# Four row groups in the first step, next heads in its tail, and constant matmuls on TensorE

**Profiler page.** One profiled execution on the slowest core, in us unless ns is written; L12 is line 12 of the kernel. 1 busy time (PEld: TensorE's weight loads), 2 busy tenths in 40 slices (PEclk: granted clock), 3 DMA queues, 4 the chain that ended last, 5 costly groups with the idle time before them and its releaser, 6 DMA issues.

```text
span 1379.0 us, 23336 instructions
## 1 busy us (share of the span) xinstructions
PE 1323.3 (96%) x7632; PEld 1084.9 (79%) x7632; DVE 906.1 (66%) x2494; ACT 584.3 (42%) x1229; POOL 406.0 (29%) x385
## 2 busy tenths in 40 slices
PE   6878879999999999999999999999999999999998
PEld 5667768888778778878778787887778887778898
DVE  5666785777667776777657776767667776653433
ACT  5544534544255434544254543455245542531111
POOL 2166652233123222323222232232222331221111
PEclk9999999999999999999999999999999999999999
DMA  7778858878597867869488775878589774852353
GB/s 272 239 232 278 282 187 219 219 166 193 153 232 180 190 167 189 205 157 218 127 223 211 184 181 153 224 174 200 137 203 218 168 197 147 194 136 92 103 204 137
DMA packets 272006, 261.62 MB, mean 190 GB/s; under 512 B 183312, under 2 KB 214032, under 8 KB 271888
## 3 DMA queue, kind: packets, MB, share of 16 engines
q1 hardware_dynamic: 243472, 223.94, 62.1%
q10 hardware_dynamic: 28416, 36.20, 9.7%
HBM read 150.99 MB, written 20.97 MB: 125 GB/s over the span
## 4 chain that ended last, share of the span: by engine, by line
PE 84%; DVE 5%; DMA 3%; issue 3%; POOL 2%; ACTq 1%; ACT 1%; SPq 0%; DVEq 0%; POOLq 0%
PE up_ps L760 24%; PE down_ps L739 23%; PE gate_ps L760 23%; PE pv_ps L694 5%; PE score_ps L665 4%; PE turn_ps L638 2%; DMA stacks<-split 2%; PE score_ps L659 1%; ACTq L410 1%; PE pt_ps L676 1%; POOL gu_lo L1177 1%; DVE x_pairs L932 1%; DMA x_in<-x_dram 1%; DVE y_in L848 1%; DVE x_in L822 0%
## 5 line engine op out<-in xcount | busy, mean ns | idle before, releaser
L1171 POOL TENSOR_TENSOR h_lo<-h_full,h_hi 128x512 fp32r<-128x512 f32 (+1 forms) x144 | 171.7, 1193 | 527.1 <-ACT h_hi L1089 526.9
L1013 ACT ACTIVATE probs<-probs,neg_max 128x128 f32<-128x128 f32 (+1 forms) x512 | 208.8, 449 | 178.2 <-DVE neg_max L862 173.2
L1089 ACT ACTIVATE h_hi<-h_full 128x512 fp32r<-128x512 f32 (+1 forms) x144 | 84.2, 585 | 343.2 <-DVE h_full L922 342.7
L932 DVE TENSOR_TENSOR x_pairs<-x_pairs,down_ps 128x512 f32<-128x512 f32 x249 | 170.0, 684 | 78.5 <-PE down_ps L739 77.7
L862 DVE CUSTOM_DVE_ANT_0 probs<-score_ps,mask 128x128 f32<-128x128 f32 (+1 forms) x512 | 162.1, 354 | 89.0 <-PE score_ps L665 79.8
L760 PE MATMUL up_ps<-yt_hi,gu_lo 128*128 128x512 f32 (+1 forms) x576 | 219.2, 381 | 0.0
L760 PE MATMUL gate_ps<-yt_hi,gu_lo 128*128 128x512 f32 (+1 forms) x576 | 218.2, 379 | 0.0
L760 PE MATMUL gate_ps<-yt_hi,gu_hi 128*128 128x512 f32 (+1 forms) x576 | 215.9, 375 | 1.8 <-POOL gu_lo L1177 0.7
L760 PE MATMUL up_ps<-yt_hi,gu_hi 128*128 128x512 f32 (+1 forms) x576 | 213.8, 371 | 0.0
L760 PE MATMUL gate_ps<-yt_lo,gu_hi 128*128 128x512 f32 (+1 forms) x576 | 213.5, 371 | 0.0
L760 PE MATMUL up_ps<-yt_lo,gu_hi 128*128 128x512 f32 (+1 forms) x576 | 213.3, 370 | 0.0
(11 more groups left out here) (93 smaller groups left out, 1977.1 us busy)
## 6 DMA issues: line engine op xcount, KB each, us to landing
gu_lo<-gu_lo_dram SPq DMA_DIRECT2D x128, 512.0 KB, 4.5
dn_lo<-dn_lo_dram SPq DMA_DIRECT2D x64, 512.0 KB, 3.9
stacks<-split SPq DMA_DIRECT2D x360, 64.0 KB, 2.7
stacks<-split ACTq DMA_DIRECT2D x360, 64.0 KB, 3.2
x_in<-x_dram SPq DMA_DIRECT2D x16, 512.0 KB, 4.2
ctx_in<-ctx_dram SPq DMA_DIRECT2D x16, 512.0 KB, 5.8
gu_lo_dram<-gu_lo SPq DMA_DIRECT2D x16, 512.0 KB, 3.3
out_dram<-x_pairs SPq DMA_DIRECT2D x32, 256.0 KB, 4.5
```

The costliest lines, as they stand in the source:

```text
L932: dve.tensor_tensor(x, x, down_bank(k, tile, step)[:], ALU.add).then_inc(down_free, 1)
L1013: act.activation(p, p, ACT.Exp, bias=neg_max[:, t % 2, tile:tile + 1], scale=-1.0).then_inc(exp_done, 1)
L1089: act.activation(h_hi[:, j % per, columns(step)], h_full[:, j % 2, columns(step)], ACT.Copy).then_inc(h_hi_done, 1)
L1171: pool.tensor_tensor(h_lo[:, j % per, columns(step)], h_full[:, j % 2, columns(step)], h_hi[:, j % per, columns(step)].bitcast(F32), ALU.s ...
```

**Timings so far.**

| what | value |
|---|---|
| time of the profiled execution | 1380.88 us |
| span in the profile | 1379.0 us |
| granted clock, mean | 0.996 |
| PE busy | 1323.3 us (96%) |
| PEld busy | 1084.9 us (79%) |
| DVE busy | 906.1 us (66%) |
| ACT busy | 584.3 us (42%) |
| POOL busy | 406.0 us (29%) |
| DMA, mean over the span | 190 GB/s |

**Computes.**

```python
def attend(q, k, v):                      # per head, S = 256, one chunk
    scores = einsum('bhqd,bhkd->bhqk', q, k) * 32 ** -0.5
    scores = where(key_index > query_index, -inf, scores)
    return einsum('bhqk,bhkd->bhqd', softmax(scores), v)

x = x + attend(layernorm(x), ctx, ctx)
y = layernorm(x)
x = x + einsum('bsh,dh->bsd', silu(y @ w_gate.T) * (y @ w_up.T), w_down)
```

**Patch.** In the first step the scores of four heads are issued together, one head in each group of 32 rows of TensorE and each into a PSUM bank of its own (`group_scores`). The first four ticks of the second step's attention (`OVERLAP = 4`) run inside the first step's tail, so that `SECOND` starts at its tick 4, and its feed-forward matmuls go 15 to a tick where there were 13. The tail has its own, earlier places for the norm, and its own banks for the transposed `y`. The odd weight pieces are rounded by GpSimd, not VectorE. The order in which the pieces are read is changed, so that the three whose low parts are made first still lie in their buffers and are not loaded again. `keep_busy`, a 512-column bfloat16 matmul on constants, runs 14 times ahead of the first transposes and twice in each of the first step's 16 head ticks. The semaphore of the transposes is split in two (`turned` and `y_turned`, and so on).

```diff
-MM_TICK = {4: 15, 2: 13}
+MM_TICK = {4: 15, 2: 15}
+OVERLAP = 4
+WARM_FIRST = 14
+WARM_PARTS = (0, 2)
...
-LO_MADE = (34, 2)
+GU_LO_MADE, DN_LO_MADE, LO_KEPT = (32, 1), (35, 2), 34
+
+def ticks_of(step):
+    if step is FIRST:
+        return range(HEADS, H_PAIR + OVERLAP)
+    return range(OVERLAP if step is SECOND else 0, TICKS)
...
+TAIL_FIRST = Tail({(34, 1): (2, 3)}, {(34, 1): 1}, {(34, 2): 2, (35, 0): 3}, {(35, 0): 2, (35, 1): 3},
+                  {(35, 0): 2, (35, 2): 3})
...
+        first_y_ps = (None, None, *down_ps)
+        first_score_ps = (gate_ps, up_ps, *down_ps)
...
+        made_early = {18: 0, 19: h_tiles, W_BUFFERS * 4 - 1: 1}
+        others = [n for n in range(pieces) if n not in made_early.values()]
+        order_read = [made_early[n] if n in made_early else others.pop(0) for n in range(pieces)]
...
+            def keep_busy():
+                pe.matmul(score_ps[:], ident[:].bitcast(BF16)[:, 0:P], mask[:].bitcast(BF16), start=True, stop=True)
...
+            def group_scores(i, g):
+                pe.wait_ge(turn_lo_done, fills(i, g) + 1)
+                if heads(i, 4 * g):
+                    pe.wait_ge(masked, 2 * heads(i, 4 * g))
+                parts = split_into(i, g)
+                for tile in range(2):
+                    for n, (q, k) in enumerate(((0, 2), (0, 3), (1, 2))):
+                        for j in range(4):
+                            rows = slice(HD * j, HD * (j + 1))
+                            mm = pe.matmul(first_score_ps[j][:, tile * 2 * P:(tile + 1) * 2 * P],
+                                           parts[rows, q, tile * P:(tile + 1) * P], parts[rows, k, :],
+                                           start=n == 0, stop=n == 2)
+                            if tile == 1 and n == 2:
+                                mm.then_inc(scores_done, 1)
...
+            def at(i, t, part, step):
+                if part == 0 and t in step.heads:
+                    if step is not FIRST:
+                        scores(i, t)
+                    elif t % 4 == 0:
+                        group_scores(i, t // 4)
...
+                if step is FIRST and t < H_PAIR and part in WARM_PARTS:
+                    keep_busy()
...
             def run(i, step):
...
+                for t in ticks_of(step):
                     for part in range(3):
...
+                        at(i, t, part, step)
+                        if step is FIRST and t >= H_PAIR:
+                            at(1, t - H_PAIR, part, SECOND)
...
+            pe.wait_ge(consts_ready, 2)
+            for n in range(WARM_FIRST):
+                keep_busy()
             pe.wait_ge(consts_ready, 4)
             turn_qk(0, FIRST.heads[0] // 4)
             run(0, FIRST)
...
-            def weights_hi(n):
-                dve.wait_ge(w_loaded[n % W_BUFFERS], 16 * (n // W_BUFFERS) + 16)
-                dve.tensor_copy(hi_weights(n), w_buffers[n % W_BUFFERS]).then_inc(w_hi_done[1], 1)
...
+            def weights_hi(n):
+                pool.wait_ge(w_loaded[n % W_BUFFERS], 16 * (n // W_BUFFERS) + 16)
+                pool.tensor_copy(hi_weights(n), w_buffers[n % W_BUFFERS]).then_inc(w_hi_done[1], 1)
```

More of the change, by code:

```diff
@@ L74, with tail @@
 VALUES_3 = {(t + 2, 0): which for (t, _), which in VALUES_1.items()}
[L77 to L83, removed]
+Tail = namedtuple("Tail", "stats moments norm turned split")
+TAIL = Tail({(21, 0): (0,), (21, 1): (1,), (34, 1): (2,), (34, 2): (3,)}, {(22, 0): 0, (34, 2): 1},
+            {(30, 1): 0, (32, 1): 1, (35, 0): 2, (35, 2): 3}, {(31, 0): 0, (33, 0): 1, (35, 2): 2, (36, 1): 3},
+            {(36, 2): 0, (37, 0): 1, (37, 1): 2, (37, 2): 3})
+TAIL_SECOND = TAIL._replace(split={(34, 1): 0, (35, 0): 1, (36, 0): 2, (36, 1): 3})
+TAIL_FIRST = Tail({(34, 1): (2, 3)}, {(34, 1): 1}, {(34, 2): 2, (35, 0): 3}, {(35, 0): 2, (35, 1): 3},
+                  {(35, 0): 2, (35, 2): 3})
+def tail(step):
+    return TAIL_FIRST if step is FIRST else TAIL_SECOND if step is SECOND else TAIL
 W_BUFFERS = 6
@@ L317, in filled_at @@
             return None if g is None or direct(i, g) else g
[L319 to L331, removed]
         def y_split_at(t, part, step):
-            tile = (Y_SPLIT_SECOND if step is SECOND else Y_SPLIT).get((t, part))
+            tile = tail(step).split.get((t, part))
             return tile if tile in step.y_tiles else None
@@ L348, in gates_ended, with y_bank @@
             return [a for kind, a, _ in ends[step.fed].get(before, []) if kind == "gate"]
+        def y_bank(tile, step):
+            return (first_y_ps if step is FIRST else y_ps)[tile]
         def attended(i):
@@ L397, in hi_weights @@
         def hi_weights(n):
+            n = order_read[n]
             if n < h_tiles:
@@ L528, in attention @@
             def attention(i, t, step):
+                if t == 3 and step not in (FIRST, LAST):
+                    load_x(i, step)
                 if t - 1 in step.heads and not on_pe(step):
@@ L584, in _ @@
             load_x(0, FIRST)
-            for t in range(FIRST.heads[0], TICKS):
+            for t in ticks_of(FIRST):
                 attention(0, t, FIRST)
@@ L590, in _ @@
                     sp.wait_ge(w_hi_done[1], pieces // 2)
[L591 to L596, removed]
+                if t >= H_PAIR:
+                    attention(1, t - H_PAIR, SECOND)
+                if t == LO_KEPT:
+                    for n in range(2):
+                        keep_gu_lo(n)
+                        load_gu(n + 2)
             keep_dn_lo(0)
@@ L600, in run @@
             def run(i, step):
[L601 to L604, removed]
+                for t in ticks_of(step):
                     attention(i, t, step)
[L607 to L610, removed]
+                    feed_forward(i, t - 1, step)
+                feed_forward(i, TICKS - 1, step)
                 store(i, step)
@@ L627, in turn_qk @@
                     pe.wait_ge(ctx_loaded, 16 * batch(i, g // 4) + 16)
[L628 to L634, removed]
+                if fills(i, g):
+                    pe.wait_ge(turn_lo_done, fills(i, g))
+                if g == 1 and i > 1:
+                    pe.wait_ge(y_lo_done, tokens(i - 1, 0) + 1)
                 c = (g % 4) * P
@@ L640, in turn_qk @@
                 mm.then_inc(turned, 1)
-            def scores(i, t):
[L643 to L662, removed]
+            def group_scores(i, g):
[12 more added lines that the diff above has]
+                                mm.then_inc(scores_done, 1)
+            def scores(i, t):
+                pe.wait_ge(stack_loaded[t // 4 % 2][t % 4], stack_count(i, t // 4))
+                pe.wait_ge(masked, 2 * heads(i, t))
+                if t == 0 and i > 1:
+                    pe.wait_ge(y_lo_done, tokens(i - 1, 1) + 1)
                 s = stacks[0:3 * HD, t // 4 % 2, t % 4]
@@ L704, in turn_y @@
                 if tile == 0:
-                    pe.wait_ge(turn_lo_done, y_use(i, tile, step))
+                    pe.wait_ge(turn_lo_done, fills(i, 3 if step is LAST_HEADS else FILLS) + 1)
                 for k in range(kd):
-                    mm = pe.transpose(y_ps[tile][:, k * P:(k + 1) * P],
+                    mm = pe.transpose(y_bank(tile, step)[:, k * P:(k + 1) * P],
                                       y_in[:, k * P:(k + 1) * P], ident[:])
-                mm.then_inc(turned, 1)
+                mm.then_inc(y_turned, 1)
             def product(i, n, step):
@@ L764, in product @@
                     mm.then_inc((gate_done, up_done)[u], 1)
+            def at(i, t, part, step):
[4 more added lines that the diff above has]
+                        group_scores(i, t // 4)
+                if part == 0 and fill_at(t, step) is not None:
+                    turn_qk(i, fill_at(t, step))
+                if part == 1 and on_pe(step) and t - LAG_T in step.heads:
+                    turn_probs(i, t - LAG_T)
+                if part == 1 and t - LAG_V in step.heads:
+                    values(i, t - LAG_V)
+                if step is FIRST and t < H_PAIR and part in WARM_PARTS:
+                    keep_busy()
+                if tail(step).turned.get((t, part)) in step.y_tiles:
+                    turn_y(i, tail(step).turned[t, part], step)
+                if step.fed and (t, part) == (ticks_of(step)[0], 0):
+                    pe.wait_ge(y_lo_done, tokens(i - 1, 1 if step is LAST else T_PAIR - 1) + 1)
+                if step.fed:
+                    for n in range(len(orders[step.fed])):
+                        if part_of(step.fed, n) == (t, part):
+                            product(i, n, step)
@@ L766, in run @@
             def run(i, step):
-                for t in range(FIRST.heads[0] if step is FIRST else 0, TICKS):
+                for t in ticks_of(step):
                     for part in range(3):
[L769 to L785, removed]
+                        at(i, t, part, step)
+                        if step is FIRST and t >= H_PAIR:
+                            at(1, t - H_PAIR, part, SECOND)
```

(120 more changed lines are left out.)

132 lines of the change are left out of this document (20 added, 112 removed).

**After the run.** Faster: a run takes 1.1% less time than it did.

The changed kernel takes 1366.71 us (median of four, 1364.72 to 1368.55) against 1381.15 us for the kernel before on the same chip: a ratio of 0.9893, with a 95% interval of 0.9875 to 0.9912, or 14.4 us less. The profiled executions span 1379.0 us before and 1365.8 us after, 13.2 us less.

The account below looks back on a forecast made before the run. The prediction took the first step as bound by TensorE (18.92 us busy of 20), its tail as mostly empty. First step 6, tail 4 and second step 6 us sum to 16 us less: 1365 us, range 1355 to 1374.

Parts of the forecast that it names:

- The scores go from 6.6 us per four heads to about 3: First step: four row groups at once shorten the score matmuls this much, 0.9 us per head, weight loads estimated in series.
- only 6 us count, since ScalarE and the weight read come next: First step: only 0.4 us per head counted, 6 us for 16 heads, with ScalarE (13.40 us of 20) and weight read next.
- the 302 GB/s that it held against the weight read's 262: First step: the weight read, 262 GB/s against 302 at a DMA share of 0.95, is among the next limits.
- The two added matmuls give back about 0.4 us per tick: First step: the two added matmuls give back about 0.4 of the 0.9 us per head gained by the scores.
- may raise the pace: First step: if the added matmuls also raise the pace, transposes gain too; three take 0.53 us in the second step.
- the prediction's slower side: Idle matmuls between exp and transpose, slow GpSimd rounding: first step grows 10 us, second stays 125 us; 1387 us, slower chance 0.05.
- The tail hides four ticks and drops three reloads, about 4 us: First step's tail, mostly empty: hides four next-attention ticks, drops three reloads; norm no earlier after last head; about 4 us gained.
- The second step goes from 38 ticks of 3.3 us to 34 of 3.5, 6 us less: Second step, 79.46 to about 204.6 us: fewer ticks, two more small matmuls in each, 119 us, 6 us less.
- DMA, as the prediction said: Second step: DMA at a share of 0.95 in its worst stretch keeps it from gaining more than the 6 us.
- Nothing later gives it back: Steps behind the first 205 us keep their order and time, so the 16 us gained stay: 1365 us.

**Why the prediction was right.**

The prediction was 1365 us, with 1355 to 1374 as its range; the kernel took 1366.71 us against 1381.15 before (ratio 0.9893, 0.9875 to 0.9912).

**The main cause, measured.** Two parts of the change carry most of it. The first is the overlap of the second step's first four attention ticks with the first step's tail. Taken out (with the 13 feed-forward matmuls per tick that it had before), the kernel took 1374.41 us and its span rose by 5.3 us of the 13.2 that the change gained: the second step, from its first gate matmul to the turn of its fourth tile, went back from 121.1 to 127.9 us, and the gate matmul came 1.7 us earlier. By the ratios to the kernel before it is 9.5 us; the ratios' intervals, 0.9875 to 0.9912 with the overlap and 0.9944 to 0.9979 without, don't meet. With the overlap out and 15 matmuls per tick it took 1376.39 us, so the packing by itself is not the cause. The second part is the four row groups together with the constant matmuls: with both taken out the kernel took 1370.81 us, its first gate matmul came 6.0 us later and its span rose by 5.1 us. In the whole times alone this second gain isn't resolved (ratio 0.9916, 0.9890 to 0.9942). That leaves 2.8 us of the span to the rest (new places in the tail, rounding on GpSimd, reordered pieces) and to interplay; this was not taken apart.

**The scores go from 6.6 us per four heads to about 3, an estimate by which weight loads stay in series.** Right in direction, mis-sized, and the reason failed: the weight loads don't stay in series, four of them, 0.18 us each, start within 10 ns of each other as the matmuls do. The 24 matmuls took 0.98 us at a granted clock of 1.00, and 1.64 us (44.11 to 45.75 us in the trace) at 0.50, which is what six took before. The Trainium skill, TensorE: Matmul & The Clock Gate, Part 3 (Packing small matmuls), says that matmuls whose tiles lie in different row groups run side by side. The trace agrees: four start within 10 ns.

**But only 6 us count, since ScalarE and the weight read come next.** Right in the number, half right in the reason. The last head's transposes came at 58.00 us in place of 63.69, 5.7 us earlier, though the scores alone had freed far more of TensorE. What took the rest is in the profile: ScalarE was busy 9.04 of 10 us from 20 to 30 us, and then TensorE stood still for 6.39 us behind the load of `x_in`, 8.9 us long while DMA was busy at 0.95. With that load cut to 32 of 512 columns (and that of `ctx_in` beside it) the hole shrank to 1.99 us and the first gate matmul came 2.7 us earlier. The prediction named neither this load nor its wait; and the 302 GB/s that it held against the weight read's 262 were no ceiling, for 354 GB/s were moved from 30 to 40 us. Nor do the 5.7 us belong to the row groups, for which they were counted: with one head's scores at a time and no constants the last head's transposes came at 64.07 us, with the row groups alone at 60.91 and with row groups and constants at 58.00. About 3 us came from each.

**The two added matmuls give back about 0.4 us per tick, and may raise the pace.** The interplay was not foreseen. With four row groups the constants bring the first gate matmul 2.9 us forward (78.43 to 75.57), and the kernel without them took 1372.17 us. With one head's scores per tick they do the opposite: the first gate matmul moved from 81.58 to 84.47 us and the time from 1370.81 to 1376.42 us, TensorE being busy 20.00 of 20 us (20 to 40 us) without them and with them, and at a granted clock of 0.50 with them. That is the mechanism of the prediction's slower side, idle matmuls in the way of the loop. It exists, and in the changed kernel the room made by the row groups kept it away. (The prediction's 1387 us for that side is not explained by the terms beside it: 1381 us and 10 us more are 1391; it comes out only if the tail's 4 us are still taken off.) Row groups without constants were worth 3.2 us at the gate matmul and no measurable difference in the whole time.

**The tail hides four ticks and drops three reloads, about 4 us.** This step failed. The tail grew by 1.8 us: the 5.7 us at the last head's transposes were 4.4 at the first norm and 3.9 at the first gate matmul. The dropped reloads were not on its path. In both kernels the last things ahead of the first gate matmul are norm, turn and split of the token tiles, and what it waits for last is their low part from VectorE; their first norm lies 7.6 us ahead of it before and 8.1 us after. The second step's ticks in between put the gate matmul 1.7 us back, as the kernel without overlap shows (73.84). In both, the second tile's transposes end at 72.4 to 72.5 us; without overlap ScalarE makes the tile's high part at once, at 72.46 us, with it only at 74.21, after the probabilities of a head of the second step. The four hidden ticks were worth something only later, in the second step, and had been counted there already.

**The second step goes from 38 ticks of 3.3 us to 34 of 3.5, 6 us less.** Right. From the first gate matmul to the turn of the third tile, the stretch that was counted, it went from 125.2 to 118.1 us, and to the fourth tile from 128.9 to 121.1. Four ticks of 3.3 us are 13 us; the other half stayed. The feed-forward work and GpSimd's low parts are the same (GpSimd was busy 77.7 of 116 us from 80 to 196 us before and 79.8 after); that they, or DMA, as the prediction said, keep the step from more was not tested.

**Nothing later gives it back.** Right: 11.7 us were gained at the fourth tile and 13.2 at the end, 1170.7 us from there to the end before and 1169.2 after. The other kernels had 1169.1 to 1170.1 us there, so the 1.5 us may be scatter.

So the sum came out close partly by luck. Predicted were 6 us in the first step, 4 in the tail, 6 in the second step and none behind it; measured, up to the end of the span, were 5.7, a loss of 1.8, then 7.8 and 1.5. The tail was wrong by 5.8 us, and 3.3 us more than counted, in the second step and behind it, made up for over half of that.

**What to carry to other kernels.**

Freeing the engine that fills a stage is worth only the distance to the next limit; here that was a DMA load and ScalarE, and of 20 to 22 us of score time taken off TensorE (16 heads, 1.65 us each before and 0.25 to 0.41 after, by the clock) 3.2 arrived at the last head of the first step by the row groups alone, and 6.1 together with the constants. Matmuls on constants are to be judged together with the room they stand in: the same ones helped by 2.9 us where TensorE had gaps and cost 2.9 us where it was full. And when work is moved into another stage's tail, count its gain once, where it was taken out, and expect the tail to grow by what its engines now do first for the other stage.

**What the runs showed of the hardware.**

- A full TensorE is no guarantee of the higher clock. With six 32-row score matmuls, six value matmuls, three transposes and two constant matmuls in a tick it was busy 20.00 of 20 us from 20 to 40 us at a granted clock of 0.50; with four row groups it was busy 11.25 of 20 us at 1.00. The Trainium skill, TensorE: Matmul & The Clock Gate, section "Why this matters for your kernels", advises to keep TensorE busy without a break for the higher clock. The measurement differs and decides: 20 us without a break left it at the lower level. At 44.4 us the same kernel went to the higher level, with the same matmuls and no pause before. What made the difference is not settled by these runs.
- The granted clock of the profile read 1.00 throughout the kernel before's first step, while three transposes took 0.87 us there, as they do in the changed kernel right where the clock reads 0.50; at 1.00 they take 0.53 us in it. The kernel with one head's scores per tick and no constants shows the same: 1.00 in the column, 0.85 to 0.90 us for three transposes from 20 to 40 us. So the durations have to be looked at beside the column. The Trainium skill, TensorE: Matmul & The Clock Gate, Part 1 (Seeing it yourself), warns that the clock's trace events have been seen to be unreliable, and these traces agree.
- One load of 512 KB took 8.9 us from issue to landing among the weight pieces at a DMA share of 0.95; the same load took 3.3 us at the start of the kernel.
- Four row groups gave the full factor of four at either level, weight loads included: 24 score matmuls took 0.98 us in them, as six in one row group did at the higher level (the kernel with one head's scores per tick, at 45.56 us), and 1.64 against 1.65 us at the lower.
- VectorE's norm of one 128x512 tile (0.55 us with GpSimd idle, in the kernel without the overlap) took 2.55 us in the kernel before, where it started beside a GpSimd instruction of 2.34 us that made a low part. In the five cases where it started while GpSimd worked (two in the kernel before, two in the changed one, one without the overlap) it took 1.28 to 2.55 us and ended 0.28 to 0.30 us after GpSimd's instruction did.
